# Front of an attention block: query and key weights multiplied on chip, the three-way split of queries and keys spread over three engines

### Which function is being tuned?

```python
xn = layernorm(x)
xd = (xn @ W_down).reshape(b, t, h, s)
keys = einsum('bthk,hik->bthi', xd, tokeys) * s ** -0.25
queries = einsum('bthk,hik->bthi', xd, toqueries) * s ** -0.25
values = einsum('bthk,hik->bthi', xd, tovalues)
attn = softmax(einsum('bqhs,bkhs->bhqk', queries, keys), axis=-1)
out = einsum('bhqk,bkhs->bqhs', attn, values).reshape(b, t, e)
x = x + layernorm(out @ W_unify + b_unify)
...  # a routed feed-forward block with norms of its own follows; the change doesn't touch it
```

### Which lines change?

The block-diagonal query and key weights are multiplied with each other once (`bd[:, u]`), so that a chunk's queries come from one product per half, and its keys are `xdT` itself. The value weights are multiplied with `W_unify` once (`wvu`), and a chunk's values are the transposed `xdT`. `W_unify` is therefore loaded ahead of the front, in a part of the region that is used later. ScalarE casts h of the keys from the banks of the `W_down` product, and casts m as well, behind the value copies; GpSimd subtracts for l. VectorE subtracts h and takes one magnitude reduction a chunk, over the h parts in bf16. `rest` and `xdT` get one buffer for each of a batch's two chunks. Declarations of semaphores are left out below.

```diff
--- before.py
+++ after.py
@@ -79,9 +79,9 @@
         wdown = sb("wdown", [P, U, E])
         tok = sb("tok", [P, 3, U, S])
         tokn = sb("tokn", [P, 3 * U, P // S, S])
-        bd = sb("bd", [P, 3 * U, P])
+        bd = sb("bd", [P, U, P])
+        wvu = sb("wvu", [P, U, E])
         spread = sb("spread", [NP, NP * DM + NP], BF16)
-        wu = sb("wu", [P, U, E])
         bu = sb("bu", [P, 1, E])
         mixk = sb("mixk", [P, 3, U])
         w1 = sb("w1", [P, U, NP * DM + NP])
@@ -143,7 +143,8 @@
 
         xn = part([P, 2, CT, E], start=REGION - 4 * CT * E)
         xnT = part([P, U, CHUNK])
-        xdT = part([P, U, CHUNK])
+        wu = part([P, U, E], start=REGION // 2)
+        xdT = part([P, 2, U, CHUNK], start=REGION - 4 * CT * E - 2 * U * CHUNK)
 
         qrows = [part([P, JH, T], BF16, start=0 if g == 0 else None) for g in range(GROUPS)]
         krows = [part([P, JH, T], BF16) for g in range(GROUPS)]
@@ -159,7 +160,8 @@
         words = PARTS * U * CHUNK
         parts = [place[:, c * words:(c + 1) * words].bitcast(BF16).rearrange("p (a u t) -> p a u t", u=U, t=CHUNK)
                  for c in range(CHUNKS)]
-        rest = place[:, CHUNKS * words:CHUNKS * words + 2 * U * CHUNK].rearrange("p (k t) -> p k t", t=CHUNK)
+        rest = [part([P, 2 * U, CHUNK], start=REGION - 4 * CT * E - 4 * U * CHUNK),
+                place[:, CHUNKS * words:CHUNKS * words + 2 * U * CHUNK].rearrange("p (k t) -> p k t", t=CHUNK)]
 
         combs = part([P, U, T], start=0)
         ysb = part([P, TILES, E])
...
@@ -254,8 +257,8 @@
         block = ctx.enter_context(nc.Block())
 
         BLOCKS_MADE, ALL_MADE = 5, 23
-        W_ATTN = 1 + 3 * U
-        W_FFN_COUNT = 3 + U + 3 + 3 + 2 + 2 + 2
+        W_ATTN = 2 + 3 * U
+        W_FFN_COUNT = 2 + U + 3 + 3 + 2 + 2 + 2
         LEVELS = 3
         FFN_STEPS = 24
 
@@ -415,9 +418,11 @@
                 if not last:
                     chunk_root(i + 2, c, used=i + 1)
                 for k in range(2 * U):
-                    pool.wait_ge(rest_ready, 2 * U * i + k + 1)
+                    pool.wait_ge(m_ready, 2 * U * i + k + 1)
                     pool.sem_inc(held, 1)
-                    pool.tensor_copy(parts[c][:, (k // U) * PARTS + 1, k % U, :], rest[:, k, :]).then_inc(m_ready, 1)
+                    w, u = divmod(k, U)
+                    pool.tensor_tensor(parts[c][:, w * PARTS + 2, u, :], rest[c][:, k, :],
+                                       parts[c][:, w * PARTS + 1, u, :], ALU.subtract).then_inc(l_ready, 1)
 
             with pool.Fori(0, B - 1) as b:
                 for c in range(CHUNKS):
@@ -499,11 +504,12 @@
                     act.dma_start(tok[:, k, u, :],
                                   w[u * P // S:(u + 1) * P // S].rearrange("h i k -> (h i) k")).then_inc(w_attn, 16)
 
+            act.dma_start(wu[:, :, :], W_unify.rearrange("(u p) e -> p u e", p=P)).then_inc(w_attn, 16)
+
             def vec(v, n):
                 return v.rearrange("(a n) -> a n", a=1).broadcast_to([n, v.shape[0]])
 
             def later_weights():
-                act.dma_start(wu[:, :, :], W_unify.rearrange("(u p) e -> p u e", p=P)).then_inc(w_ffn, 16)
                 act.dma_start(bu[:, 0, :], vec(b_unify, P)).then_inc(w_ffn, 16)
                 act.dma_start(mixk[:, :, :], mix_kernel.rearrange("k (u p) -> p k u", p=P),
                               allow_slow_non_contiguous=True).then_inc(w_ffn, 16)
@@ -527,9 +533,10 @@
                 act.dma_start(gam[:, 0, :], vec(gamma, P)).then_inc(w_ffn, 16)
                 act.dma_start(bet[:, 0, :], vec(beta, P)).then_inc(w_ffn, 16)
 
-            for k in range(3 * U):
-                act.wait_ge(bdT_done, 3 * U)
-                act.copy(bd[:, k, :], psum[:, 4 * BANK + k * P:4 * BANK + (k + 1) * P]).then_inc(bd_ready, 1)
+            act.wait_ge(bd_done, 1)
+            act.copy(bd[:, :, :], bank(4)[:, 0:U * P].rearrange("p (u k) -> p u k", u=U)).then_inc(bd_ready, 1)
+            act.wait_ge(bd_done, 2)
+            act.copy(wvu[:, :, :], bank(5).rearrange("p (u e) -> p u e", u=U)).then_inc(bd_ready, 1)
 
             def transposed(i):
                 for u in range(U):
@@ -540,21 +547,31 @@
 
             def chunk(b, c, first, last):
                 i = CHUNKS * b + c
+                if not first:
+                    act.wait_ge(rest_ready, 2 * U * (i - 1))
+                    act.sem_inc(held, 1)
                 for u in range(U):
                     act.wait_ge(wd_done, U * i + u + 1)
-                    act.copy(xdT[:, u, :], bank(2 + u)).then_inc(xdT_copied, 1)
+                    act.copy(xdT[:, c, u, :], bank(2 + u)).then_inc(xdT_copied, 1)
                 if not (last and c == CHUNKS - 1):
                     transposed(i + 1)
                 if not first:
                     act.wait_ge(parts_stored[c], 16 * 2 * PARTS * b)
+                    act.wait_ge(largest_ready, i - 1)
+                    act.sem_inc(held, 1)
                 for k in range(2 * U):
-                    act.wait_ge(qk_done, 2 * U * i + k + 1)
-                    act.copy(parts[c][:, (k // U) * PARTS, k % U, :], bank(4 + k)).then_inc(h_ready, 1)
+                    if k < U:
+                        act.wait_ge(q_done, U * i + k + 1)
+                    act.copy(parts[c][:, (k // U) * PARTS, k % U, :], bank(4 + k if k < U else k)).then_inc(h_ready, 1)
                 for u in range(U):
                     act.wait_ge(v_done, U * i + u + 1)
                     act.sem_inc(held, 1)
                     act.copy(vall[:, bass.ds(U * b + u, 1), c * CHUNK:(c + 1) * CHUNK].rearrange("p n t -> p (n t)"),
-                             bank(2 + u)).then_inc(v_copied, 1)
+                             bank(6 + u)).then_inc(v_copied, 1)
+                for k in range(2 * U):
+                    act.wait_ge(rest_ready, 2 * U * i + k + 1)
+                    act.sem_inc(held, 1)
+                    act.copy(parts[c][:, (k // U) * PARTS + 1, k % U, :], rest[c][:, k, :]).then_inc(m_ready, 1)
 
             for c in range(CHUNKS):
                 chunk(0, c, True, False)
@@ -576,6 +593,7 @@
                     act.activation(probs[:, s % PROBS, :], bank(2 * SLOT[s], 2), ACT.Exp,
                                    scale=SCALE).then_inc(exp_done, 1)
 
+            act.wait_ge(l_ready, 2 * U * (B * CHUNKS - 1))
             exps(0, True)
             with act.Fori(1, NPAIR) as n:
                 exps(n, False)
@@ -760,23 +778,19 @@
 
                 i = CHUNKS * b + c
                 if not first:
-                    dve.wait_ge(l_ready, 2 * U * i)
+                    dve.wait_ge(l_ready, 2 * U * (i - 1))
                 for k in range(2 * U):
                     w, u = divmod(k, U)
                     dve.wait_ge(h_ready, 2 * U * i + k + 1)
-                    dve.tensor_tensor(rest[:, k, :], bank(4 + k), parts[c][:, w * PARTS, u, :], ALU.subtract)
-                    dve.tensor_reduce(amax[:, bass.ds(CHUNKS * b + c, 1), k:k + 1].rearrange("p n k -> p (n k)"),
-                                      bank(4 + k), X, ALU.max,
-                                      apply_absolute_value=True).then_inc(rest_ready, 1)
-
-            def last_parts(b, c):
-
-                i = CHUNKS * b + c
-                for k in range(2 * U):
-                    w, u = divmod(k, U)
-                    dve.wait_ge(m_ready, 2 * U * i + k + 1)
-                    dve.tensor_tensor(parts[c][:, w * PARTS + 2, u, :], rest[:, k, :],
-                                      parts[c][:, w * PARTS + 1, u, :], ALU.subtract).then_inc(l_ready, 1)
+                    whole = bank(4 + u) if w == 0 else xdT[:, c, u, :]
+                    dve.tensor_tensor(rest[c][:, k, :], whole, parts[c][:, w * PARTS, u, :],
+                                      ALU.subtract).then_inc(rest_ready, 1)
+
+            def magnitudes(i, c):
+
+                dve.tensor_reduce(amax[:, bass.ds(i, 1), :].rearrange("p n (w u) -> p (n w) u", w=2),
+                                  parts[c].rearrange("p (w r) u t -> p w r u t", w=2)[:, :, 0], X, ALU.max,
+                                  apply_absolute_value=True).then_inc(largest_ready, 1)
 
             for c in range(CHUNKS):
                 chunk_statistics(0, c)
@@ -788,15 +802,15 @@
                     dve.wait_ge(xn_ready, CHUNKS * b + c + 1)
                     chunk_statistics(b + 1, c)
                 first_rests(b, c, first)
+                magnitudes(CHUNKS * b + c, c)
                 if not last:
                     normalise(b + 1, c, False)
                 if last and c == CHUNKS - 1:
                     score_bound()
-                last_parts(b, c)
 
             def score_bound():
 
-                dve.wait_ge(rest_ready, 2 * U * B * CHUNKS)
+                dve.wait_ge(largest_ready, B * CHUNKS)
                 dve.tensor_reduce(amaxb[:, :, :], amax.rearrange("p (b c) k -> p b k c", c=CHUNKS), X,
                                   ALU.max).then_inc(bound_step, 1)
```

(32 more changed lines are left out.)

### What does the profiler show before the change?

How to read it: one execution, slowest core, us unless ns; L and a number is a source line. 1 busy time by engine, 2 the same in 40 slices (tenths; PEclk the granted TensorE clock), 3 DMA queues, 4 the chain that set the end, 5 groups by cost and what they waited for, 6 DMA issues and landing times.

```text
span 894.3 us, 18854 instructions
## 1 busy us (share of the span) xinstructions
PE 785.8 (88%) x7326; PEld 347.7 (39%) x7326; DVE 339.4 (38%) x829; ACT 614.2 (69%) x751; POOL 101.1 (11%) x120
## 2 busy tenths in 40 slices
PE   4956979999999999999999999997399999999880
PEld 2533533333333333333333333335245755546260
DVE  7955960110111011100110111005654879784944
ACT  2433449998999999999999999993435154261211
POOL 5412220000000000000000000001100013121212
PEclk9979889999999999999999999999779999999995
DMA  5599340551554245424552454000000001000011
GB/s 155 171 184 214 122 151 19 74 68 23 57 71 58 29 56 71 58 35 50 71 62 31 50 71 64 7 0 1 0 1 0 1 1 47 1 25 23 7 41 47
DMA packets 43901, 49.62 MB, mean 55 GB/s; under 512 B 9317, under 2 KB 31278, under 8 KB 43862
## 3 DMA queue, kind: packets, MB, share of 16 engines
q1 hardware_dynamic: 37218, 46.89, 30.5%
q10 hardware_dynamic: 6644, 2.23, 1.4%
HBM read 31.93 MB, written 17.17 MB: 55 GB/s over the span
## 4 chain that ended last, share of the span: by engine, by line
PE 65%; DVE 13%; ACT 8%; issue 7%; SPq 2%; DMA 2%; POOL 2%; POOLq 0%; DVEq 0%; ACTq 0%
PE psum L1207 24%; PE psum L1223 22%; ACT region L576 6%; PE psum L1333 5%; PE psum L1308 4%; PE psum L1261 2%; DMA qk_parts<-comb 2%; PE psum L1282 2%; DVE region L949 2%; PE psum L1132 1%; SPq L301 1%; PE psum L1144 1%; POOL ln_v_rstd L394 1%; DVE region L1009 1%; PE psum L1289 1%
## 5 line engine op out<-in xcount | busy, mean ns | idle before, releaser
L576 ACT ACTIVATE region<-psum 128x1024 f32<-128x1024 f32 x512 | 471.5, 1215 | 11.7 <-PE psum L1207 11.7
L1207 PE MATMUL psum<-region 99*32 99x512 bf16 x4096 | 291.7, 383 | 13.3 <-ACT region L576 7.6
L1223 PE MATMUL psum<-region 128*32 128x512 f32 x2048 | 266.5, 593 | 2.2 <-issue 1.9
L1207 PEld LDWEIGHTS psum<-region 99*32 99x32 bf16 x4096 | 98.0, 95 | 264.6 <-issue 119.6
L863 DVE STREAM_TRANSPOSE region<-psum 128x512 f32<-128x512 f32 x32 | 22.9, 717 | 430.9 <-PE psum L1223 430.8
L1308 PE MATMUL psum<-region,w 128*128 128x512 f32 (+1 forms) x160 | 81.6, 634 | 8.3 <-DVE vall L978 8.3
L1223 PEld LDWEIGHTS psum<-region 128*32 128x32 f32 x2048 | 62.4, 110 | 57.9 <-issue 6.5
L1333 PE MATMUL psum<-w,vall 128*128 128x256 f32 (+1 forms) x320 | 71.8, 382 | 0.0
L1333 PEld LDWEIGHTS psum<-w,vall 128*128 128x128 f32 (+1 forms) x320 | 59.9, 190 | 11.3 <-issue 3.3
L646 ACT CAST region<-psum 128x512 bf16<-128x512 f32 (+1 forms) x40 | 22.9, 584 | 59.6 <-PE psum L1321 58.4
L437 POOL COPY region<-vall 128x512 f32 (+1 forms) x16 | 9.8, 614 | 416.9 <-PE psum L1223 416.9
(11 more groups left out here) (128 smaller groups left out, 606.6 us busy)
## 6 DMA issues: line engine op xcount, KB each, us to landing
region<-qk_parts SPq DMA_DIRECT2D x192, 128.0 KB
qk_parts<-comb SPq DMA_DIRECT2D x48, 256.0 KB, 3.2
xall<-in_L_attn_x SPq DMA_DIRECT2D x8, 512.0 KB, 3.5
out<-region SPq DMA_DIRECT2D x8, 512.0 KB, 2.9
w<-in_L_ffn_W ACTq DMA_DIRECT2D x2, 288.0 KB
w<-in_L_ffn_W ACTq DMA_DIRECT2D x1, 512.0 KB
shift_parts<-zeros SPq DMA_DIRECT2D x1, 384.0 KB, 2.3
region<-shift_parts SPq DMA_DIRECT2D x14, 24.0 KB
```

What stands on the lines that cost most here:

```text
L576: act.activation(probs[:, s % PROBS, :], bank(2 * SLOT[s], 2), ACT.Exp, scale=SCALE).then_inc(exp_done, 1)
L1207: ins = pe.matmul(bank(2 * SLOT[s] + c)[strip:strip + 32, :], krows[g][0:ROWS, j, kt * P + strip:kt * P + strip + 32], qrows[g][0:ROWS, j, ...
L1223: ins = pe.matmul(bank(6 + c)[j * 32:(j + 1) * 32, :], vst[g][:, kt, j, :], probs[:, (m * JH + j) % PROBS, c * CHUNK:(c + 1) * CHUNK], sta ...
```

### What were the times without the change?

| | |
|---|---|
| median of three runs | 895.23 us (894.29 to 896.12) |
| the profiled execution's own time | 895.98 us |
| its span | 894.3 us |
| busy share PE / DVE / ACT / POOL | 88% / 38% / 69% / 11% |
| mean share of the DMA engines, 40 to 60 us and 60 to 80 us | 0.98 and 1.08 |
| granted clock of TensorE, 80 to 100 us and 100 to 120 us | 0.83 and 1.00 |
| first score (L1207) in the chain of waits | 128.64 us |

### What happened to the run time?

Run time stayed within half a per cent, up by 0.26%.

The changed kernel took 896.76 us (median of 20 runs, 894.53 to 900.06) against 894.77 us of the kernel before (20 runs, 891.75 to 897.63). The ratio is 1.0026, with a 95% interval of 1.0013 to 1.0038. It is slower by a quarter of a per cent, where a gain of 6.5 us was forecast.

The account below looks back on a forecast made before the run. The gain was to come in the front, up to the first score, bound by VectorE, then transfers, then TensorE and ScalarE in turns. 895.2 - 4 - 2.5 = 888.7 us, 8 times in 10 between 884 and 894.

Parts of the forecast that it names:

- the first stretch: Start of the front, where two chunks go through, bound by VectorE; forecast to end about 4 us earlier.
- The third parts leave VectorE: First two chunks: four third parts of about 0.6 us per chunk move to GpSimd, ending near 40.5 us instead of 44.7.
- The transfers only move forward with their start: Second stretch, to 87 us: bound by transfers of parts and rows, bytes unchanged, so it only moves forward by 4 us.
- Late chunks shorter by 1.25 us each: Third stretch, TensorE and ScalarE taking turns: a chunk falls from 5.96 to 4.7 us, 2.5 us for two cycles.
- The end stays at its length: Last part of the front (remainders, magnitudes, bound): forecast to take as long as before.
- The rival of the prediction: Early unify weights hold masks 2 us, hand-offs take back 4 us, late cycles 1 us longer: about 899 us; slower 0.08.

### Why was the prediction wrong?

The prediction was 888.7 us, 6.5 us less than before, and 2 us more than before was measured. The main cause is a collision that the sum had no term for: GpSimd's new two-input subtractions, which make the third bf16 part of each query and key tile, hold up VectorE's normalisation, which the change leaves as it was. Four tiles that took 1.66 us took 3.68 us. With the subtractions moved back to VectorE and the rest of the change kept, the kernel took 892.12 us, a ratio to the kernel before of 0.9967 against 1.0026 for the change as a whole: moving them to GpSimd cost about 5 us. With the subtractions left on GpSimd and only VectorE's normalisation put ahead of its magnitude pass, out of their way in the late chunks, it took 892.12 us as well (ratio 0.9972). Without the collision the change gains 2.5 to 3 us, still less than half of the 6.5 that were forecast; the rest of the miss is in the first stretch and in the transfers behind it.

In what follows the early chunks are the first two, the late chunks those from the fifth on, and the flag is the last step of the bound, behind which TensorE starts the scores.

- **"The third parts leave VectorE", 4 us earlier in the first stretch: failed.** The forecast took 0.6 us for each third part off VectorE and charged GpSimd 1.2 us each, and charged VectorE nothing for what GpSimd does beside it. Both sizes were right (0.62 and 1.17 us). But VectorE lost 2.0 us in the normalisation in return, and the early load of the unify weights put everything 0.7 us later (an idle 0.60 us ahead of the masks). The second chunk's remainders ended at 39.3 us and not at 37. (The 40.7 us that the forecast had for them before the change is the end of the last magnitude; the last remainder ended at 40.06.) The forecast also let GpSimd end 3.5 us behind the remainders; it was 5.3 us (39.3 to 44.6), as ScalarE casts the second parts only behind its value copies: the first of these casts started at 39.17 us, 1.9 us behind the end of the first remainder. So the third parts ended 2.3 and 1.8 us later than forecast, at 44.6 us, where they had before.
- **The transfers only move forward with their start: failed where it could be seen.** With a one-input copy in the subtraction's place the stores of the last early part started 4.1 us earlier than in the changed kernel and the fifth chunk 1.7 us earlier. With the normalisation ahead of the magnitudes they started 0.9 us earlier and the fifth chunk 0.3 us later. With the weights on a semaphore of their own it was 0.7 and 1.1 us. These are single executions that differ by about a microsecond for no cause that was found; only the first pair is clear of that, and there not half of the lead came through. Why was not tried.
- **Late chunks shorter by 1.25 us each: the mechanism was right, and the collision turned it around.** TensorE's products and ScalarE's five copies behaved as forecast. From first cast to first cast, the late chunks took 10.8, 10.8 and 10.7 us before and 11.1, 11.8 and 9.9 us in the changed kernel. In the second of them TensorE waited 2.06 us for the normalisation and then ran its two products in 3.13 us instead of 1.86, partly at 1.2 GHz (a granted clock of 0.50 at 109 to 110 us). The wait belongs to the collision; the half clock doesn't follow from it, as the kernel with the unify weights on a semaphore of their own waited as long and kept full clock. With the normalisation put ahead of the magnitudes the three chunks took 10.8, 9.05 and 9.06 us, and the stretch from the fifth chunk to the flag 36.5 us against 39.9 before and 40.4 in the changed kernel. The first of the three gained nothing by it: its `W_down` product ran at a granted clock of 0.64 (90 to 96 us) before and with the exchange, 5.7 us against 3.7 at full clock, which the forecast had no term for.
- **The end stays at its length: missed, but it was paid back.** TensorE's first score came 4.98 us behind the flag, and 1.55 us before the change. All five experiments show 4.8 to 6.2 us, so it comes with the change and not with the collision. The kernel before, though, stalls where its score loop begins. From its chain of waits:

```profile
127.09 1.55 issue
...
202.44 1.88 issue
```

  There ScalarE sat idle for 2.17 us (to 205.84 us). The changed kernel has no such stall. From the flag to the start of the last exponential it is 479.56 us before (126.94 to 606.50) and 479.63 after (127.24 to 606.87), and 479.4 to 481.3 in the five experiments. The wait only changed its place.
- **The rival of the prediction had the outcome's sign, and not its reason.** It had the late weights and the hand-offs behind ScalarE taking the gain, at 899 us. The weights cost 0.7 us in the trace and 0.06% in the time. The hand-offs account for part of the early stretch, but the late gain came back with an exchange of two VectorE calls that leaves them alone.
- **What stays open:** the two profiled executions reach the flag within 0.3 us of each other, and the medians of 20 runs are 2 us apart. Most of this is which executions were profiled: that of the kernel before took 1.2 us more than its median (895.98 against 894.77), that of the changed kernel 0.6 us less (896.15 against 896.76), and the executions of the changed kernel lie between 894.53 and 900.06 us. Part of that spread is behind the front: from the start of the last exponential to the end of the span, where all seven kernels do the same work, their profiles have 285.8 to 288.9 us. What makes it was not tried, so the 5 us of the collision rest on the medians, and the traces place only part of them: 2.06 us of TensorE's wait in one late chunk. The flag came 3.6 us earlier than in the changed kernel with the normalisation ahead and 5.1 us with the third parts on VectorE, but also 2.3 us earlier with nothing moved but the semaphore.

The Trainium skill has this collision in "SBUF — State Buffer", section "Who interferes with whom": VectorE in a mode that uses two ports shares one pair with GpSimd, and "Whoever issues first gets the shared pair for the whole instruction; the other fully blocks". By that rule, each tile issued beside back-to-back subtractions should wait for one of them, if the normalisation runs in such a mode, which no row here says. The trace agrees with the wait: 1.03 to 1.24 us a tile beside subtractions of 1.18 us, 0.41 with GpSimd quiet, and GpSimd hardly slowed (1.18 us against a median of 1.16). It also says that a reduction on VectorE doesn't contend, and the magnitude pass took 2.28 us beside the subtractions and 2.28 without them.

### What carries over to other kernels?

Before work is moved from VectorE to GpSimd, list what VectorE will run beside it. Here an f32 pass from SBUF to SBUF with one tensor input waited for about a whole GpSimd instruction each time, so short tiles beside long passes paid again and again (1.03 to 1.24 us for 0.40); a reduction (2.28 us beside the subtractions and without them) or a pass that reads PSUM (0.68 to 0.69 us in all 32 of the kernel before, beside GpSimd's casts and without) can stand there instead, and an exchange of two calls was worth 5 us here. Relieving an engine is no gain until the chain shows that nothing else waits at the same place: with the third parts back on VectorE the kernel was faster, although VectorE was busier.

### What did the runs show of the hardware that was not expected?

- Both kernels show the collision with a plain memset too. The first normalised tile of the second chunk lasts 3.68 us, as long as GpSimd's 3.51 us memset of the key rows beside it (from 16.20 us before, 16.91 after), and the four tiles take 5.78 us in both.
- A VectorE subtraction with both inputs in SBUF was held up as well: with the normalisation first, two of the second chunk's remainders took 2.25 us from 38.08 us on, while GpSimd's subtractions began at 38.53; without them beside it such a pair takes 1.28 us.
- TensorE's first instruction behind the jump into the scores came 1.55 us after the flag (VectorE's last step of the softmax bound) in the kernel before and 4.8 to 6.2 us in the six others, with nothing else to wait for in the trace, while the loop's entry some 75 us later stalled only in the first. The Trainium skill, "Runtime: NRT & Kernel Launch", section "Instruction fetch mechanics", says that a taken branch whose target lies outside the fetched pages waits for a transfer. The traces list queues of kind `instruction`, and in each of the six long waits these moved a packet (one of 0.02 MB on q8, one of 0.01 MB on q14), in the wait of 1.55 us none. For which engine they were, and whether the wait was for them, no trace shows; q8 moves such a packet in the changed kernel at 200 to 206 us too, where nothing stalls. Moving the flag forward moved the first score with it, so such a stall is read from the flag to the end of the score loop, not from its own length.
